# Attention of a Perceiver block on one core, rewritten over pairs of kv heads

## The edit

The attention is unrolled over 8 pairs of turns. Q of both batches is made once, ahead of the first scores, from 16 column blocks of Wq with 256 moving columns, and kept in `q_all`. V is made with the context rows on the partitions, for two heads at a time, straight into the layout of use; half of it is kept in `xn_hi` and `xn_lo`, which are free after Q. The first layernorm is moved into the attention, beside the first context, and `x` is loaded there. Batch 1's context is turned inside the second head of the fourth pair. Banks, semaphores and loads are reassigned: three banks for scores and turned probabilities, a 512 KB buffer for Wo. The mixer and the experts stay as they are. New lines, cut to the core:

```diff
...
+    def wq_split(u, hi):
+        n = u % 3
+        if n == 2:
+            return (a.w_hi if hi else a.w_lo)[:, :]
+        return (a.v_hi if hi else a.v_lo)[:, 4 * n:4 * n + 4, :].rearrange("p i d -> p (i d)")
+    def wo_split(u, hi):
+        if u == 2 * HEADS - 1:
+            return (a.wv_hi if hi else a.wv_lo)[:, :, :, :].rearrange("p k j d -> p (k j d)")
+        return (a.w_hi if hi else a.w_lo)[:, :]
+    def values(i, n, hi):
+        if i < SB // 2:
+            return (a.v_hi if hi else a.v_lo)[:, i:i + n, :]
+        return (t.xn_hi if hi else t.xn_lo)[:, i - SB // 2:i - SB // 2 + n, :]
+    def k_bank(h, c):
+        return (A if h % KVH == 0 else J)[c % 2]
...
+            for i in range(2):
+                load_ctx(0, i)
+            load_wk(0)
             for b in range(BATCH):
+                sp.dma_start(t.x_res[:, b, :], x[b]).then_inc(x_in, 16)
+            for i in range(2, 2 * CH):
+                load_ctx(0, i)
+            load_wq(0)
+            load_wq(1)
+            load_mask(0)
+            load_wv(0)
+            for u in range(2, UNITS):
+                load_wq(u)
+                if u == 7:
+                    load_wv(1)
+                    load_wk(1)
+            load_wo(0)
+            load_mask(1)
+            load_wv(2)
+            load_quietly(sp)
+            load_wk(2)
+            load_wo(1)
+            for p in range(PAIRS_OF_HEADS):
+                first, second, after = 2 * p, 2 * p + 1, 2 * p + 2
+                turning = after == KVH
+                if turning:
+                    load_ctx(1, 0)
+                    load_ctx(1, 1)
+                load_wk(after + 1)
+                load_wv(after + 1)
+                load_wo(2 * second)
+                if turning:
+                    for i in range(2, 2 * CH):
+                        load_ctx(1, i)
+                load_wv(after + 2)
+                load_wo(2 * second + 1)
+                load_wo(2 * after)
+                load_wk(after + 2)
+                load_wo(2 * after + 1)
...
+            for p in range(PAIRS_OF_HEADS):
+                first, second, after = 2 * p, 2 * p + 1, 2 * p + 2
+                softmax(first, 0)
+                softmax(first, 1)
+                hi_k(second)
+                hi_q(second)
+                hi_p(first)
+                hi_ot(first)
+                hi_wk(after)
+                hi_wv(after)
+                softmax(second, 0)
+                hi_wo(2 * first + 1)
+                softmax(second, 1)
+                if after == KVH:
+                    for i in range(SB):
+                        hi_ctx(1, i)
+                elif after < HEADS:
+                    hi_k(after)
+                hi_q(after)
+                hi_wv(after + 1)
+                hi_wo(2 * second)
+                hi_p(second)
+                hi_ot(second)
+                if after == KVH:
+                    hi_k(after)
+                if after < HEADS:
+                    v_steps(p + 1)
+                else:
+                    hi_wo(2 * second + 1)
...
+            def project_q(u):
+                pe.wait_ge(wq_lo, u + 1)
+                if u == 0:
+                    pe.wait_ge(ln_lo, 4)
+                if u < 2:
+                    pe.wait_ge(ctx_lo, SB - 1 + u)
                 else:
+                    pe.wait_ge(q_copied, u - 1)
+                wh, wl = wq_split(u, True), wq_split(u, False)
+                ks = [slice(k * HD, (k + 1) * HD) for k in range(KD)]
+                split3(pe, J[u % 2][:, 0:TOK], [((wh[:, ks[k]], wl[:, ks[k]]), (t.xn_hi[:, k, :], t.xn_lo[:, k, :]))
+                                                for k in range(KD)], True, True).then_inc(q_filled, 1)
+            def project_v(p, f):
+                pe.wait_ge(wv_lo, 2 * p + 2)
+                if f >= 2:
+                    pe.wait_ge(v_lo, FILLS * p + f - 1)
+                elif p == 0:
+                    pe.wait_ge(q_copied, UNITS - 1 + f)
+                elif f == 0:
+                    pe.wait_ge(rb_read, 2 * p)
+                elif 2 * p == KVH:
+                    pe.wait_ge(ctx_lo, 2 * SB)
+                else:
+                    pe.wait_ge(k_lo, CH * 2 * p + CH)
+                for q in range(2):
+                    at = slice((2 * f + q) * P, (2 * f + q + 1) * P)
+                    mm = split3(pe, J[f % 2][:, q * 2 * HD:(q + 1) * 2 * HD],
+                                [((a.ctx_hi[:, k, at], a.ctx_lo[:, k, at]),
+                                  (a.wv_hi[:, k, :, :].rearrange("p j d -> p (j d)"),
+                                   a.wv_lo[:, k, :, :].rearrange("p j d -> p (j d)"))) for k in range(KC)], True, True)
+                mm.then_inc(v_filled, 1)
...
+            def scores(h, between=None):
+                pe.wait_ge(k_lo, CH * h + CH)
+                pe.wait_ge(q_lo, h + 1)
                 for j in range(2):
                     for c in range(CH):
                         u = j * CH + c
                         if u == 0:
+                            if h:
+                                pe.wait_ge(pt_lo, GR * h)
+                        elif u >= 3:
+                            pe.wait_ge(scores_read, 2 * CH * h + u - 2)
+                        at = slice(c * HALF, (c + 1) * HALF)
+                        split3(pe, A[u % 3][:, :], [((a.q_hi[:, j, :], a.q_lo[:, j, :]), (a.k_hi[:, at], a.k_lo[:, at]))],
                                True, True).then_inc(scores_filled, 1)
+                    if j == 0 and between is not None:
+                        between()
+            def turn_probs(h, r):
+                if r == 0:
+                    pe.wait_ge(exp_done, 2 * h + 2)
+                if r >= 3:
+                    pe.wait_ge(pt_lo, GR * h + r - 2)
+                for q in range(2):
+                    for j in range(2):
+                        s = (2 * r + q) * P
+                        mm = pe.transpose(A[r % 3][:, (2 * q + j) * P:(2 * q + j + 1) * P], a.p[:, j, s:s + P],
+                                          t.ident[:, :])
+                mm.then_inc(pt_filled, 1)
...
+            def weigh_values(h):
+                pe.wait_ge(v_lo, FILLS * (h // 2 + 1))
+                for r in range(3):
+                    turn_probs(h, r)
+                if h:
+                    pe.wait_ge(ot_lo, h)
+                ds = slice(h % 2 * HD, (h % 2 + 1) * HD)
                 for r in range(GR):
                     if r == 5:
+                        broadcast_inverse(h)
+                    pe.wait_ge(pt_lo, GR * h + r + 1)
+                    pairs = []
+                    for q in range(2):
+                        i, at = 2 * r + q, slice(q * 2 * SEQ, (q + 1) * 2 * SEQ)
+                        pairs.append(((values(i, 1, True)[:, 0, ds], values(i, 1, False)[:, 0, ds]),
+                                      (a.pt_hi[:, r % 3, at], a.pt_lo[:, r % 3, at])))
+                    mm = split3(pe, PVB[:, 0:2 * SEQ], pairs, r == 0, r == GR - 1)
                     if r + 3 < GR:
+                        turn_probs(h, r + 3)
                 mm.then_inc(pv_filled, 1)
...
+            for c in range(CH):
+                for i in range(4 * c, 4 * c + 4):
+                    turn_ctx(0, i)
+                if c:
+                    project_k(0, (c - 1,))
+            project_k(0, (CH - 1,))
+            for n in range(4):
+                pe.wait_ge(ln_xn, n // 2 + 1)
+                for k in range(4):
+                    at = (4 * (n % 2) + k) * P
+                    mm = pe.transpose(LNB[n][:, k * P:(k + 1) * P], a.p[:, n // 2, at:at + P], t.ident[:, :])
+                mm.then_inc(ln_turned, 1)
+            for u in range(UNITS):
+                project_q(u)
+            for f in range(FILLS):
+                project_v(0, f)
+            for p in range(PAIRS_OF_HEADS):
+                first, second, after = 2 * p, 2 * p + 1, 2 * p + 2
+                scores(first)
+                project_k(second)
+                weigh_values(first)
+                scores(second, between=lambda: project_out(first, 0))
+                if after == KVH:
+                    for i in range(SB):
+                        turn_ctx(1, i)
+                        if i == 8:
+                            project_out(first, 1)
+                elif after < HEADS:
+                    project_k(after, range(2))
+                    project_out(first, 1)
+                    project_k(after, range(2, CH))
+                else:
+                    project_out(first, 1)
+                weigh_values(second)
+                if after == KVH:
+                    project_k(after)
+                if after < HEADS:
+                    for f in range(FILLS):
+                        project_v(p + 1, f)
+                        if f == 1:
+                            project_out(second, 0)
+                        if f == 4:
+                            project_out(second, 1)
+                else:
+                    project_out(second, 0)
```

(241 more changed lines are left out.)

541 lines of the change are left out of this document (216 added, 325 removed).

## What the kernel has to compute

```python
q = (text_hidden @ Wq).reshape(B, T_text, N_HEADS, HEAD_DIM).transpose(0, 2, 1, 3)
k = (vision_tokens @ Wk).reshape(B, T_vis, N_KV_HEADS, HEAD_DIM).transpose(0, 2, 1, 3)
v = (vision_tokens @ Wv).reshape(B, T_vis, N_KV_HEADS, HEAD_DIM).transpose(0, 2, 1, 3)
k = jnp.repeat(k, GROUPS, axis=1)
v = jnp.repeat(v, GROUPS, axis=1)
scores = jnp.einsum('bhtd,bhsd->bhts', q, k) / scale
...
attn = jax.nn.softmax(scores, axis=-1)
...
out = jnp.einsum('bhts,bhsd->bhtd', attn, v)
out = out.transpose(0, 2, 1, 3).reshape(B, T_text, N_HEADS * HEAD_DIM)
return out @ Wo
```

## Where the time went without the edit

| | |
|---|---|
| median of 3 runs | 2239.13 us (2236.68 to 2240.16) |
| the profiled execution | 2238.9 us, its span 2237.1 us |
| mean granted TensorE clock | 0.963 |
| PE busy, of the span | 93% |
| VectorE, ScalarE, GpSimd busy | 61%, 42%, 44% |
| first score matmul of batch 0 starts | 82.8 us |
| first and last add of attention to `x_res` | 461.3 and 880.7 us |

### One profiled run, no edit

The page is one execution under the profiler, slowest core; times in us unless marked ns, Lnnn a source line. Parts: engine busy times, 40 slices in busy tenths (PEclk is TensorE's granted clock), DMA queues, the critical chain, the costliest instruction groups (busy, mean ns, idle before and its releaser), DMA issues. The chain is left out here.

```text
span 2237.1 us, 37822 instructions
## 1 busy us (share of the span) xinstructions
PE 2069.7 (93%) x13302; PEld 1856.8 (83%) x13302; DVE 1370.6 (61%) x2506; ACT 930.6 (42%) x1355; POOL 987.7 (44%) x492
## 2 busy tenths in 40 slices
PE   4699999979999997599999986999999999999998
PEld 3588888868888886588888875999999999999998
DVE  4144444444454445589999975666666666666665
ACT  3244445434444444343443433444444444444443
POOL 1122222112232221266666652666666666666664
PEclk7899999989999998799999996999999999999999
DMA  4121121140212111345444429999999999999990
GB/s 130 29 76 47 47 66 47 42 132 30 65 47 75 47 38 55 91 116 136 114 131 122 123 56 160 206 210 186 183 190 184 186 183 184 185 183 185 182 195 22
DMA packets 351599, 262.07 MB, mean 117 GB/s; under 512 B 68800, under 2 KB 342208, under 8 KB 351488
## 3 DMA queue, kind: packets, MB, share of 16 engines
q1 hardware_dynamic: 351488, 260.62, 55.5%
HBM read 259.51 MB, written 1.05 MB: 116 GB/s over the span
## 5 line engine op out<-in xcount | busy, mean ns | idle before, releaser
L1452 POOL TENSOR_TENSOR f_w_lo<-f_wt,f_w_hi 128x1024 fp32r<-128x1024 f32 x198 | 540.5, 2730 | 329.7 <-ACT f_w_hi L1469 329.6
L71 PE MATMUL bank<-t_xn_hi,f_w_hi 128*128 128x256 f32 x1584 | 449.5, 284 | 2.5 <-DVE f_w_lo L1521 1.7
L72 PE MATMUL bank<-t_xn_lo,f_w_hi 128*128 128x256 f32 x1584 | 449.6, 284 | 0.0
L73 PE MATMUL bank<-t_xn_hi,f_w_lo 128*128 128x256 f32 x1584 | 447.6, 283 | 1.0 <-issue 1.0
L1469 ACT ACTIVATE f_w_hi<-f_wt 128x1024 fp32r<-128x1024 f32 x297 | 313.9, 1057 | 77.0 <-DVE f_wt L1507 76.7
L246 POOL TENSOR_TENSOR a_w_lo<-a_w_nat,a_w_hi 128x2048 fp32r<-128x2048 f32 x32 | 147.6, 4612 | 382.5 <-ACT a_w_hi L297 375.5
L71 PEld LDWEIGHTS bank<-t_xn_hi,f_w_hi 128*128 128x128 f32 x1584 | 298.6, 189 | 7.3 <-DVE f_w_lo L1521 2.4
L73 PEld LDWEIGHTS bank<-t_xn_hi,f_w_lo 128*128 128x128 f32 x1584 | 302.2, 191 | 1.2 <-issue 1.2
L72 PEld LDWEIGHTS bank<-t_xn_lo,f_w_hi 128*128 128x128 f32 x1584 | 299.1, 189 | 3.7
L1507 DVE STREAM_TRANSPOSE f_wt<-f_nat 128x512 f32<-128x512 f32 x396 | 245.8, 679 | 9.1 <-PEq L1206 9.0
L71 PE MATMUL bank<-a_ctx_hi,a_kv_hi 128*128 128x512 f32 x512 | 206.1, 403 | 27.9 <-POOL a_kv_lo L246 17.9
(11 more groups left out here) (238 smaller groups left out, 4728.6 us busy)
## 6 DMA issues: line engine op xcount, KB each, us to landing
f_nat<-in_L_ffn_w SPq DMA_DIRECT2D x352, 256.0 KB, 6.7
m_nat<-in_L_attn_in_proj_w SPq DMA_DIRECT2D x256, 128.0 KB, 3.2
f_nat_c<-in_L_ffn_w SPq DMA_DIRECT2D x64, 512.0 KB, 11.5
a_w_nat<-in_L_xattn_Wq SPq DMA_DIRECT2D x16, 1024.0 KB, 5.4
a_w_nat<-in_L_xattn_Wo SPq DMA_DIRECT2D x16, 1024.0 KB, 4.9
m_nat_c<-in_L_attn_out_proj_w SPq DMA_DIRECT2D x32, 512.0 KB, 5.0
f_nat_c<-in_L_ffn_w SPq DMA_DIRECT2D x32, 384.0 KB, 9.4
f_nat<-in_L_ffn_shared_w SPq DMA_DIRECT2D x44, 256.0 KB, 9.8
```

What stands on the lines that cost most here:

```text
L71: pe.matmul(out, sh, mh, start=first and i == 0, stop=False)
L72: pe.matmul(out, sh, ml, start=False, stop=False)
L73: mm = pe.matmul(out, sl, mh, start=False, stop=last and i == n - 1)
L1452: pool.tensor_tensor(f.w_lo[:, at.par, w, :], f.wt[:, at.par, w, :], f.w_hi[:, at.par, w, :].bitcast(F32), ALU.subtract).then_inc(lo_done, 1)
```

## Timing with the edit

Change in run time: -2.3%.

The changed kernel takes 2187.16 us (median of 4 runs, 2185.5 to 2189.8) against 2239.64 us, ratio 0.9769, 95% interval 0.9752 to 0.9786: 52.5 us less. The prediction had 91 us less. The attention stage ends at 834.0 us instead of 881.4 (the last add to `x_res` starts at 833.3 instead of 880.7).

A forecast was written before the change was run, and what follows sets the result against it. The prediction took TensorE to bound the attention stage. Terms of -54, -25, -12, -20, +8 and +16 us summed to -87 us, a little more if the clock rises earlier, giving 2148 us, range 2115 to 2190.

The forecast's parts named there:

- 54 us of matmul work: Attention, TensorE: Q -40 us, V's projection +8 us and V's transposes at least -22 us, summed to -54 us.
- another 33 us from the waits: Attention, beyond matmul work: kv split -25, layernorm -12, second batch -20, Wq loads +8, probabilities +16 us.
- Q, 40 us less: Q projection: 768 matmuls of 128 columns (86 us) become 384 of 256 (46 us), -40 us.
- its worst case: Attention: half-speed Wq pieces with PE at low clock, +45 us; score banks and hand-overs, +64 us; about 2,260 us.
- V, forecast +8 us for the projection and -22 us for the transposes: V: 768 matmuls of 512 columns become 1536 of 256, +8 us; 64 groups of four transposes go, at least -22 us.
- The vector loads, forecast -25 us: Second kv split: its 17.9 us wait goes as vector loads queue behind later weights; with the clock, -25 us.
- The hand-over of the probabilities, forecast +16 us: Attention heads: probabilities turned directly ahead of use expose copy and subtraction, about 1 us in each of 16 heads.
- The second batch's start, forecast -20 us: Batch boundary: the second batch's turning moves into a head, -20 us of idle time and low clock.
- The layernorm, forecast -12 us: Attention: the layernorm no longer stands ahead of the context, -12 us.
- Wq, forecast +8 us: Before the first score: 16 half-megabyte Wq loads, 43 us against 46 us of matmuls, nearly tie, +8 us.

The follow-up runs named there:

- three kernels: The changed kernel (2187.16 us), and the changed kernel with V's transposes put back (2215.8 us) or with the probabilities turned earlier (2162.8 us).

## Afterwards

### Why the prediction was right in its direction and 39 us off in its size

The main cause of the 52.5 us is less matmul time on TensorE, which bounds the attention: its busy time there fell from 800.6 to 746.7 us, by 53.9 us, while its idle time went from 80.8 to 87.3 us. The forecast of 2148 us (2115 to 2190) had 54 us of matmul work, and took another 33 us from the waits that the waits did not give. The measured 2187.2 us lie 3 us inside the upper end of a wide range. That the matmul sum came out to 0.1 us is luck: its terms, measured one by one, add up to 60 us (below), and the difference is low clock at the start of Q (2.5 us) and some 4 us that stay open.

- **Q, 40 us less because half as many matmuls of twice the columns do it: right.** 768 matmuls of 128 columns became 384 of 256. Leaving out 384 of the 768 in the kernel before took 44.3 us off it (2240.1 to 2195.8), 0.115 us each. At the full clock a matmul of 128 columns costs nearly what one of 256 does (0.112 against 0.120 us to the next start), so half the count is nearly half the time. But the forecast took the full clock for granted there (only its worst case had the low one): with the new Q stage made in 128-column matmuls again, TensorE ran at 1.2 GHz all through it, and the stage took 163.1 us instead of 48.6.
- **V, forecast +8 us for the projection and -22 us for the transposes: right in kind, the second 6 us too small.** The 256-column matmuls of V start every 0.120 us, as forecast. The 64 groups of four transposes, put back into the changed kernel, cost 28.6 us: the count had left out that the matmul behind them also starts its successor 0.08 us late.
- **The vector loads, forecast -25 us: wrong, and the largest error.** The prediction took the price of the slow vector loads to go with the 17.9 us wait for the second kv split, because they were queued behind later weights. The wait went and the price stayed. With the vectors read in contiguous rows (which leaves their elements in another order) the kernel before took 19.7 us less (2240.7 to 2221.1) and the changed one 18.8 us less (2187.2 to 2168.4). What stood behind them was a weight load before; now it is a 14.2 us gap of TensorE in the first scores, which waits for no semaphore that the trace shows. That the loads cause the gap is shown: it is there in three kernels while they are under way, at two places of the program, and gone with contiguous rows. That TensorE lacks its instructions is read from the traces and not shown by a run of its own: no packet of the instruction queue came through between 91 and 135 us, where without the slow loads there were packets at 87, 104 and 118 us, and TensorE went on at 137.9 us. The three kernels stopped some 30 us and 247, 252 and 248 matmuls after the first of D's loads was issued; with Q in 128-column matmuls, at half the clock, TensorE made only 204 in the 43 us until the loads had landed, and did not stop. The Trainium skill, "Runtime: NRT & Kernel Launch", section "Instruction fetch mechanics", says that a sequencer fetches its next page of instructions through a DMA queue of its own while it executes the current one, and that the cost of crossing a block's boundary is "mostly hidden". This trace agrees that instructions come by DMA, in queues apart from that of the loads, but does not say whose packets they are; and by the reading above it has a case where the fetch was not hidden, at 14.2 us. The Trainium skill, "DMA: Bandwidth & Descriptors", section "Rules for kernel authors", says that a load whose last dimension is not contiguous becomes one descriptor per element. The traces agree: the three vectors have 12,544 elements, in 384 rows when they are contiguous, and with contiguous rows the load queue of the whole run has 12,160 packets fewer (351,744 to 339,584).
- **The hand-over of the probabilities, forecast +16 us: too small.** Turned directly ahead of their use, they made TensorE wait 30.1 us, 1.9 us a head (the longest single wait 2.5 us; the prediction's worst case had 4 us a head), where the kernel before waited 0.9 us because Q's matmuls lay between. Turning two groups ahead of the last K chunk took the wait to 14.1 us and the kernel from 2187.2 to 2162.8 us; 16 of these 24.3 us are the wait. The prediction counted about 1 us a head, for one copy and one subtraction; in the trace ScalarE and VectorE still have the last K chunk and Q's split ahead of the first group.
- **The second batch's start, forecast -20 us: too large.** Idle time at the batch boundary went from 19.2 us (430 to 505 us) to 12.5 us (400 to 480 us), and the granted clock there only from 0.84 to 0.87. Taken over the whole stage the waits at the turning of the context grew from 19.8 to 28.4 us, 16.1 of them for VectorE's low part: the turning now has two banks instead of four, and VectorE has the layernorm to do between. Which of the two matters was not tried; 11.7 of the 16.1 us stand at the first context, beside the layernorm, and 4.4 at the second, where there is none.
- **The layernorm, forecast -12 us, and Wq, forecast +8 us: the first nearly right, the second too large.** The 12.0 us wait for the layernorm at the start is gone, but the waits at the turning of the first context grew from 11.3 to 18.7 us; all in all TensorE's idle time ahead of the first scores fell by 9.7 us (32.0 to 22.3). No wait is put down to the loads of Wq, though a load brought half the bytes in nearly the time of one before (512 KB in 5.0 us, 1,024 KB in 5.4). The Q stage takes 98.5 - 49.9 = 48.6 us, 2.5 us above 384 x 0.120 us, and these are its first 26 matmuls, which ran at 1.2 GHz for 5.6 us.

In sum, TensorE's time in the attention of the two profiled runs goes from 881.4 to 834.0 us like this: -53.9 us busy; of its waits -17.9 (second kv split), -12.0 (layernorm), +9.5 (the 14.2 us gap less shorter ones that went), +8.6 (turning of the context), +29.2 (hand-over) and -10.9 (all smaller ones, 5.2 of them at V's transposes). That is -47.4 us. The rest of the 52.5 us lies behind the attention, in code that was not changed, and no term of the change accounts for it.

### What to carry to other kernels

A wait whose cause is a slow transfer does not go when the transfer is moved: find out what else will be in the queues while it runs, instructions among them, or make the transfer fast; here element-wise loads of three small vectors cost 19 to 20 us in both kernels, through a weight load in the one and a gap of TensorE in the other, and contiguous rows took that away (a finished kernel would still have to put the elements back in order). When work is taken off the bounding engine, look for what it covered: the Q projection hid the copy and the subtraction of the first probabilities, and without it the hand-over cost some 30 us, 16 of which came back by turning two groups ahead of the last K chunk. Count transposes and small matmuls by the distance between starts, and count the late start of the matmul behind them too.

### What the runs showed of the hardware that was not expected

- A stage of 128-column matmuls can run at half the clock from end to end: with Q made batch by batch the granted clock fell to 0.50 (1.2 GHz) 0.8 us into the stage and stayed there for over 156 us, with TensorE busy all the time, and the kernel took 97.5 us more. The same Q with 256 columns entered its stage at 1.2 GHz and had 2.4 GHz from about 55.5 us on, 5.6 us into it; in the kernel with the probabilities turned earlier it also entered at 2.4 GHz, fell to 1.2 after 0.8 us, and was back 3.3 us later. In the kernel before, between K and the weighing, the 128-column matmuls of Q ran at 2.4 GHz (granted clock 1.00 from 168.2 to 173.6 us).
- At 1.2 GHz matmuls of 128 and of 256 columns have the same start distance (0.213 us both in the Q stages); at 2.4 GHz it is 0.112 and 0.120 us.
- TensorE stood 14 to 16 us without waiting for any semaphore, in three kernels at two places of the program (the first scores, and the last fill of V ahead of them), while element-wise loads of small vectors were under way; with contiguous loads it did not, nor at half the clock, where D's loads took up to 40.5 us as well.
